# Attention loads that wait for the last scores, a later output projection, and a one-step bias of the values

**Profiler page.** How to read it: one execution, slowest core, us unless ns; L and a number is a source line. 1 busy time by engine, 2 the same in 40 slices (tenths; PEclk the granted TensorE clock), 3 DMA queues, 4 the chain that set the end, 5 groups by cost and what they waited for, 6 DMA issues and landing times.

```text
span 1764.6 us, 30454 instructions
## 1 busy us (share of the span) xinstructions
PE 1639.2 (93%) x11520; PEld 1070.2 (61%) x11520; DVE 1236.1 (70%) x3020; ACT 907.6 (51%) x1778; POOL 1002.0 (57%) x562
## 2 busy tenths in 40 slices
PE   2699999999999999997599999999999999998997
PEld 2578877888788877875355554555545555454532
DVE  3467777777777777765498877788877888767730
ACT  2344544445444555442116666566665666655674
POOL 6734444443333330100418877988878888886885
PEclk9799999999999999996559999999999999999998
DMA  4313333233333332222636667557675575748342
GB/s 85 36 18 88 77 77 64 48 71 77 77 73 84 73 73 61 73 61 60 162 78 132 149 139 169 114 121 166 144 168 106 122 180 129 170 100 182 82 92 66
DMA packets 102657, 178.45 MB, mean 101 GB/s; under 512 B 29085, under 2 KB 63953, under 8 KB 91601
## 3 DMA queue, kind: packets, MB, share of 16 engines
q0 software_dynamic: 17712, 73.03, 22.7%
q1 hardware_dynamic: 83264, 102.66, 22.4%
q10 hardware_dynamic: 1536, 0.82, 0.2%
HBM read 66.37 MB, written 47.97 MB: 65 GB/s over the span
## 4 chain that ended last, share of the span: by engine, by line
PE 45%; DVE 2%; DMA 2%; issue 1%; ACT 1%; POOL 0%; SPq 0%; POOLq 0%; ACTq 0%; DVEq 0%
PE ab L1403 15%; PE ab L1349 13%; PE ab L1318 12%; DVE part_max L1552 2%; PE ab L1377 2%; PE ab L1361 1%; DMA ks<-scr_hi 1%; PE ab L1332 1%; ACT probs L1476 1%; DMA probs<-probs 1%; PE ab L1325 0%; DMA qs<-scr_lo 0%; POOL prob_sum L1526 0%; SPq L1229 0%; DVE res L1589 0%
## 5 line engine op out<-in xcount | busy, mean ns | idle before, releaser
L1552 DVE TENSOR_REDUCE part_max<-ab 128x1 f32<-128x512 f32 x960 | 595.1, 682 | 141.2 <-PE ab L1318 139.5
L1476 ACT ACTIVATE probs<-ab 128x512 f32<-128x512 f32 x960 | 499.5, 602 | 309.1 <-PE ab L1403 295.8
L1526 POOL TENSOR_TENSOR prob_sum<-prob_sum,probs 128x2048 f32<-128x2048 f32 x118 | 551.3, 4672 | 66.7 <-DMA probs<-probs 32.4
L122 POOL DMA_INDIRECT emb<-in_emb,idx_blk x256 | 246.0, 961 | 342.0 <-PE tb L445 235.3
L1318 PE MATMUL ab<-ks,qs 96*128 96x512 f32 x960 | 407.3, 437 | 18.5 <-DMA qs<-scr_lo 11.6
L1403 PE MATMUL ab<-qs,ks 98*128 98x512 f32 x960 | 408.0, 431 | 5.8 <-ACT probs L1476 5.8
L1403 PEld LDWEIGHTS ab<-qs,ks 98*128 98x128 f32 x960 | 182.9, 192 | 226.2 <-ACT probs L1476 121.4
L1349 PE MATMUL ab<-probs,vs 128*32 128x512 f32 x1920 | 258.2, 610 | 0.0
L1318 PEld LDWEIGHTS ab<-ks,qs 96*128 96x128 f32 x960 | 192.4, 201 | 79.5 <-DVE part_max L1552 29.0
L379 POOL TENSOR_SCALAR resid<-h,res_scale,shift 128x256 f32<-128x256 f32 x64 | 40.7, 647 | 195.5 <-DVE shift L874 195.0
L1526 POOL TENSOR_TENSOR prob_sum<-probs 128x2048 f32<-128x2048 f32 x15 | 68.6, 4571 | 55.7 <-ACT probs L1476 55.6
(11 more groups left out here) (186 smaller groups left out, 2858.4 us busy)
## 6 DMA issues: line engine op xcount, KB each, us to landing
probs<-probs POOLq DMA_DIRECT2D x59, 1024.0 KB, 7.1
ks<-scr_hi SPq DMA_DIRECT2D x70, 256.0 KB, 6.4
scr_hi<-hi SPq DMA_DIRECT2D x52, 256.0 KB, 3.4
scr_lo<-lo SPq DMA_DIRECT2D x52, 256.0 KB, 3.7
ks<-scr_lo SPq DMA_DIRECT2D x35, 256.0 KB, 6.8
vs<-scr_v SPq DMA_DIRECT2D x35, 256.0 KB, 8.2
scr_v<-v SPq DMA_DIRECT2D x16, 512.0 KB, 3.8
qs<-scr_hi SPq DMA_DIRECT2D x112, 64.0 KB, 8.4
```

The lines of the kernel that those rows point to most:

```text
L122: pool.indirect_dma_start(emb[:, par, tile, ECOL[i]:ECOL[i + 1]], None, tables[i], bass.IndirectOffsetOnAxis(ap=idx_blk[:, par, i, tile:ti ...
L1476: act.activation(probs[:, kt % RING, j * 512:j * 512 + 512], score_bank[i % 3][:, :], ACT.Exp, scale=SCALE).then_inc(sem("unit_emptied"), 1)
L1526: pool.tensor_tensor(acc, other, probs[:, kt % RING, :], ALU.add)\
L1552: dve.tensor_reduce(part_max[:, r % 2, qt, j:j + 1], max_bank[i % 3][:, :], AX.X, ALU.max)\
```

**Timings so far.**

| what | value |
|---|---|
| time, median of 3 runs | 1771.03 us (1765.8 to 1774.14) |
| the profiled execution: its own time, its span | 1766.35 us, 1764.6 us |
| TensorE (PE) busy | 1639.2 us, 93% of the span |
| VectorE, GpSimd, ScalarE busy | 1236.1, 1002.0, 907.6 us |
| chain that ended last, TensorE's share | 45% |
| row maxima's reduction (L1552), VectorE | 960 x 682 ns |
| adds of probabilities (L1526), GpSimd | 118 x 4672 ns |
| bias of the values (L975), VectorE | 64 x 415 ns (median) |

**Task.**

```python
for e in range(4):                        # quarter e uses the first 256 / 2**e features
    xe = x[:, e * n:(e + 1) * n, :]       # n = 512 tokens
    xm = layernorm(xe)[..., :d // 2 ** e]
    qs.append(xm @ q_w[:, :m].T + q_b); ks_.append(xm @ k_w[:, :m].T + k_b); vs.append(xm @ v_w[:, :m].T + v_b)
...                                       # 8 heads of 32, 2048 queries and keys
attn = softmax(einsum('bhqd,bhkd->bhqk', q, k) * scale)
attn_out = einsum('bhqk,bhkd->bhqd', attn, v)
...
out = attn_out[:, sl, :m] @ o_w[:m, :m].T + o_b[:m]   # for each quarter, added to x
```

**Change tried.** The loads of keys and of queries wait for the last score product of the task whose buffer they take; the loads of values still wait for the last product with the values. The keys' loads are issued first, then the queries', then the values'. `PROJECT_AT` goes from 8 to 11. In the first stage the bias of the values is added to both token tiles of a bank in one step.

```diff
-                        for tile in range(2):
-                            ins = dve.tensor_tensor(
-                                v2[:, :, 2 * half + tile, :],
-                                bank_of("v2", n, half)[:, tile * D:tile * D + D].rearrange("p (h d) -> p h d", h=H),
-                                fv_b[:, :].rearrange("p (h d) -> p h d", h=H), ALU.add)
-                        ins.then_inc(emptied("v2", n, half)[0], 1)
+                        dve.tensor_tensor(
+                            v2[:, :, 2 * half:2 * half + 2, :].rearrange("p h t d -> p t h d"),
+                            bank_of("v2", n, half)[:, :].rearrange("p (t h d) -> p t h d", t=2, h=H),
+                            fv_b[:, :].rearrange("p (h d) -> p h d", h=H).unsqueeze(1).broadcast_to([P, 2, H, DH]),
+                            ALU.add).then_inc(emptied("v2", n, half)[0], 1)
...
-    TOTAL_AT, INVERT_AT, BACK_AT, OUT_AFTER, PROJECT_AT = 2, 3, 5, 3, 8
+    TOTAL_AT, INVERT_AT, BACK_AT, OUT_AFTER, PROJECT_AT = 2, 3, 5, 3, 11
...
+                def scored(g):
+
+                    sp.wait_ge(sem("unit_done"), QB + NU * g + seq.index(("scores", KT - 1, QB - 1)) + 1)
+
                 def load_queries(g):
 
                     if g >= 3:
-                        sp.wait_ge(sem("pv_done"), KT * (g - 2))
+                        scored(g - 3)
...
-                def load_head(m):
+                def load_keys(m):
                     g0, g1, b, h = loads[m]
                     if after[m] is not None:
-                        sp.wait_ge(sem("pv_done"), KT * (after[m] + 1))
+                        scored(after[m])
...
+
+                def load_values(m):
+                    g0, g1, b, h = loads[m]
+                    if after[m] is not None:
+                        sp.wait_ge(sem("pv_done"), KT * (after[m] + 1))
...
-                def load_heads(goal, done):
-
+                def heads(goal, done):
+
+                    first = made[0]
                     while made[0] < len(loads) and loads[made[0]][0] <= goal and \
                             (after[made[0]] is None or after[made[0]] <= done):
-                        load_head(made[0])
                         made[0] += 1
+                    return range(first, made[0])
 
                 def turn(g):
-                    load_heads(g + 2, g - 1)
+                    new = heads(g + 2, g - 1)
+                    for m in new:
+                        load_keys(m)
                     if g and g + 2 < TASKS:
                         load_queries(g + 2)
+                    for m in new:
+                        load_values(m)
...
-                load_heads(0, -1)
-                load_queries(1)
-                load_heads(1, -1)
-                load_queries(2)
-                load_heads(2, -1)
+                for g in range(3):
+                    new = heads(g, -1)
+                    for m in new:
+                        load_keys(m)
+                    if g < 2:
+                        load_queries(g + 1)
+                    for m in new:
+                        load_values(m)
```

**Outcome.** Change in run time: -1.5%.

The changed kernel takes 1743.28 us (median of 4 runs, 1738.86 to 1744.57); the kernel before took 1768.42 us (median of 4 runs, 1765.8 to 1774.14). The ratio is 0.9849, with a 95% interval of 0.9815 to 0.9883: faster by 1.5%, some 25 us. The profiled execution took 1742.02 us, its span is 1739.5 us, 25.1 us less than before. Two of the 25 runs of the kernel before beside the first four experiments (2544.81 and 5119.29 us) and one of the ten with the projection alone (3150.61 us) were slow ones, and no ratio or mean counts them.

The account below looks back on a forecast made before the run. TensorE was taken to set the attention's pace. Key waits 4.7, projection wait 10.4, clock 10.3 and bias 1 made 26 us; less 6 for a return, 20 us gave 1751 us, range 1741 to 1763.

Parts of the forecast that it names:

- The wait before the projection: Attention, before the output projection: TensorE's five waits of 10.4 us go, through earlier loads and a projection three key tiles later.
- The key waits: Attention, start of new heads: TensorE's three waits for keys, 4.7 us, go because loads start some 5 us earlier.
- The allowance for a return: Attention, two or three tiles after the projection: ScalarE needs GpSimd's late adds, so some wait returns; 6 us taken off.
- The clock: Attention, four stretches around the projection: TensorE's lower granted clock after the wait costs 10.3 us, counted as gained.
- The values' bias: First stage: one step of 512 elements in place of two of 256 saves VectorE time; 1 us counted.
- The forecast way to a slower time: Attention, 14 tasks: earlier loads hit the old task's last merge, TensorE waits for the total; about 1790 us, slower: 0.04.

Follow-up runs that it names:

- the first four experiments: Four kernels, ratios to the kernel before: earlier loads alone 0.9891, later projection alone 0.99, new order of loads alone 0.9984, one-step values' bias alone 1.0006.

**Why the prediction was right in kind and its gain 5 us short.**

**Main cause of the measured outcome.** The kernel went from 1768.4 to 1743.3 us because TensorE, which sets the pace of the attention, no longer waits at the tasks that follow a bulk load of new heads: 4.7 us of waits for keys and 10.4 us before the output projection fell to 0, and its clock falls less often behind such waits. The wait before the projection came from DMA traffic: loads of 3.8 MB (4.9 in task 12) were issued shortly ahead of a 1 MB merge of probabilities by DMA. In task 3 of the kernel before, the merge's queue moved nothing for its first 3.6 us while the loads' queue moved 0.82 MB; GpSimd idled 3.7 to 6.9 us for the merge in three tasks, and the normalisation behind it came too late for a projection at key tile 8. Two parts of the change each take this wait away, and they overlap: with the loads alone (5 us earlier, projection still at tile 8) the kernel took 1746.1 us and that wait was 3.3 us; with the projection alone at tile 11 it took 1747.2 us and the wait was 0. Their gains, 21.7 and 20.7 us, do not add up to 42; together they gave 25. That this is more than the loads alone give is not shown: the 95% intervals of the ratio overlap, 0.9815 to 0.9883 for the whole change and 0.9832 to 0.995 for the loads alone. That the loads' traffic is what delayed the merge was shown by a kernel that left the times of the keys' loads and of the projection as they were, and held back the loads of queries and values until the merge had been issued: 1749.0 us, with 1.2 us left of the wait. It also issues the keys first, which by itself changed nothing that could be measured (1765.5 us).

**The key waits (4.7 us counted) were right.** With the loads released by the last scores they fell to 0. With the new order of the loads but the old waits they stayed at 4.3 us, and the time was 0.9984 of the kernel before (0.9954 to 1.0014): the start counts, not the order.

**The wait before the projection (10.4 us counted) was right, the reason too.** The prediction named the merge behind the loads, and said that both the earlier loads and the later projection take the wait away. Moving the projection alone took all of it away, moving the loads alone all but 2.7 us in task 12 and 0.6 in the last task.

**The allowance for a return (6 us taken off) is the step that failed.** The prediction held that GpSimd's adds would be as late as before, and that ScalarE and then TensorE would wait for them two or three tiles later. In the changed kernel TensorE waits 2.1 us for ScalarE, against 2.3 in the same part of the kernel before: nothing came back. The adds are not as late, since the earlier loads also let the merge land earlier, 7.6 us after its issue where it was 11.0; the prediction had said that of the loads itself, in its paragraph on the projection, and then not used it. And where only the projection moves and the adds are as late as ever, one new wait of 1.9 us for ScalarE came back, in one task of four. So 6 us was too much in either case.

The forecast of 1751 us lies 7.7 us above the measured 1743.3. Of these, 2.6 are its starting point, 1771.0 us from three runs where four give 1768.4. The gain itself was 25.1 us where 20 was forecast: 6 too few by the allowance, some 3 too many by the clock and the bias below, and about 2 that no term explains.

**The clock (10.3 us counted) was over-counted, by about 2 us.** The prediction took all of the fall of the granted clock around the projection as a result of the wait. Without any wait there the changed kernel's trace still shows the clock at 0.91 over 18 us and 0.73 over 25 us around two projections, 8.4 us lost, against 12.0 us in the trace before (10.3 around the projections, and 1.7 behind a key wait, which was not counted): 3.6 us gained in these two traces. One trace is a poor measure of it. Each run gives its mean granted clock and span, and (1 - clock) x span estimates the time lost to the lower clock; averaged over runs this is 93.1 us before (23 runs) and 84.9 us after (4 runs), so that about 8.2 of the 24.4 us between the means of the same runs are clock, and the rest, 16.2 us, is close to the 15.1 us of waits that went.

**The values' bias (1 us counted) cannot be told from nothing.** Alone it gave 1.0006 of the time before (0.9979 to 1.0032). TensorE's wait for x_t fell by 3.1 us in its trace, but the time did not follow.

**The forecast way to a slower time did not come.** The earlier loads were to run into the last merge of the old task and hold up the total of each task; the waits of TensorE in the changed kernel's attention have no line for the total.

A point stays open: why the clock falls in the changed kernel around the projections of tasks 7 and 11 but not in task 3, which issues matmuls of the same shapes. No run isolates this.

**What to carry to other kernels.**

When an engine that sets the pace waits for a result that passes through a DMA, look at what else the DMA engines were given just before: a load that nobody waits for yet can still be the cause, and moving it, forward by 5 us or back by some 18 us, was worth about as much here (21.7 and 18.1 us) as moving the consumer (20.7 us). Two remedies for one wait are not added up; count the wait once, and let the second remedy only cover what the first leaves. A return of the wait further on is to be counted only where the late producer stays late, and even there only for what the buffers in between do not cover: with the consumer alone moved, 1.9 us came back of 10.4. And totals of waits are compared over the same part of the work, not over the same microseconds, when one kernel is ahead of the other.

**What the runs showed of the hardware.**

A transfer of one queue can be held up by the load on another. The loads go out from SyncE's queue and the merge from GpSimd's. In task 3 the merge landed 10.8 us after its issue in the kernel before, 7.4 us in the changed one, and 7.3 us with the loads of queries and values held back. What differs is mostly the start: its first packets moved about 4 us after the issue with loads still queued (3.6 of them with nothing but loads moving), and about 1.4 us after it in the other two. In task 12 of the kernel before, nothing of the merge moved from its issue at 1598.10 us to 1604 us, and it landed after 14.0 us; from 1604 to 1610 us the two queues then moved like this (packets, MB, share of 16 engines):

```profile
q0 software_dynamic: 131, 1.04, 83.8%
q1 hardware_dynamic: 149, 0.28, 16.1%
```

The Trainium skill, in "DMA: Bandwidth & Descriptors" under "Queues, rings and completion order", says that each DMA engine takes turns between the queues that have work for it, packet by packet. The 131 and 149 packets of these 6 us would fit such turns; the 3.6 and 6 us before, in which only the loads moved, do not show them, and why the merge could not start then no run here shows.

TensorE's clock goes with most of the spread of the kernel before. Over 23 runs from 1759 to 1776 us, the time and (1 - clock) x span have a correlation of 0.95; which waits of each run the clock followed is not known. The clock fell to the lower of its two levels (1.2 for 2.4 GHz) behind waits of 1.4 to 4.8 us, but also with no idle time at all. In the changed kernel's task 7 TensorE ran two groups of small projection matmuls, and the third score product of L1419 behind them took 0.63 us, where one of the same 512 columns took 0.40 a few microseconds later:

```profile
1326.31 1.10 PE L1393 MATMUL ab<-ow_t,o_out 64*128 64x64 f32 x8
1327.35 1.07 PE L1393 MATMUL ab<-ow_again,o_out 32*128 32x32 f32 x8
1328.35 0.50 PE L1419 MATMUL ab<-qs,ks 98*128 98x512 f32 x1
...
1329.47 0.63 PE L1419 MATMUL ab<-qs,ks 98*128 98x512 f32 x1
...
1334.33 0.40 PE L1334 MATMUL ab<-ks,qs 96*128 96x512 f32 x1
```

So a wait of a few microseconds often, but not always, costs TensorE more than its length, and the clock can also fall without one. Here that was right behind small matmuls; that they are the cause is not shown.
